# A graph kernel on one core: VectorE's third batch of messages goes ahead of a score, and two normalisations become one

## The chip, the cores and the metric

The kernel runs on one core of a Trainium2 chip. The time is what the device takes for one launch, in microseconds (us). Engines are named as in the profile: PE is TensorE, DVE is VectorE, ACT is ScalarE, POOL is GpSimd, SP is SyncE.

## The reference, cut to what matters

There are 6250 nodes of 256 features and 100,000 edges (src, dst), sorted by dst. Four parts follow each other: a graph attention of two layers, a mixture of experts over all nodes, a sparse graph sum, and a second mixture of experts with routes for each token.

```python
# an attention layer (8 heads of 32), run twice
q, k, v = (h @ W).reshape(n, H, 32)
e = sum(q[dst] * k[src], -1) / sqrt(32)
a = exp(e - segment_max(e, dst)[dst])
alpha = a / (segment_sum(a, dst)[dst] + 1e-09)
agg = segment_sum(v[src] * alpha[:, :, None], dst)
h = layer_norm(agg @ Wo + h, g, b)

# the last part: normalised once plainly, once with gamma and beta
x = x + L1_ffn(_layernorm(x))
#   in L1_ffn: xn = (x - mu) * rsqrt(var + 1e-5) * gamma + beta
#              logits = xn @ Wr + br; top 2 of 8 experts; gelu(xn @ W1[e] + b1[e]) @ W2[e] + b2[e]
```

## The kernel before, in words

Everything is in fp32 on 128 partitions. The nodes lie in tiles of 128, NT = 50 tiles with one spare, in large buffers in SBUF (`rows_a`, `rows_b`, `rows_c`). A part of the work is a `Block`, with a program for each engine; the engines meet at its end.

**Attention** (`attention`, from L936 on, run for both layers). The edges are cut into 832 items of 128 edges, four items are a batch (208 in a layer), and four batches are a block (BLOCKS = 52). Three blocks make a round, because the ring of gathered rows holds three blocks; a loop runs over the rounds, and the 52nd block is written out behind it. The engines' programs for each block k are these.

- GpSimd (L966) gathers for each item the rows of K and V of 128 source nodes from HBM into the ring.
- TensorE spreads the ranks of the nodes (`node_distance` L1088, `edge_distance` L1095), which ScalarE turns into one-hot matrices (L1009, L1015). `expand` (L1104) multiplies the one-hot matrix by the Q rows, so that each edge has the Q of its target in PSUM. `turn_scores` (L1128) transposes the block's scores, `turn_ends` (L1132, L1133) and `carry_columns` (L1138) help the maximum of a segment over the block's edges, `turn_weights` (L1144 to L1148) puts the weights back. `add_up` (L1118, with a zero matmul L1121 behind each) sums the messages of a batch by target node; ScalarE copies finished sums out (L1023).
- VectorE works in the order that `phase` at the end of `attention` gives: `local_max` (L1243, L1244), score of batch 4k+4, `carry` (L1253 to L1261), score of 4k+5, `merge` (L1267 to L1272), score of 4k+6, `rescale_sums` (L1279, L1281), then messages 4k and 4k+1, score 4k+7, messages 4k+2 and 4k+3. A `score` is a product (L1212, counts `multiplied`) and a reduction (L1217, counts `reduced`); a `message` (L1226, counts `messages`) multiplies the gathered V rows by the weights, in place.
- TensorE's order in block k, in four quarters q: spread, (q = 2: transposed weights), for q < 2 the sum of batch 4k+q-2, (q = 0: ends, q = 1: carry columns), the first half of the expand of batch 4k+q+5, (q = 3: transposed scores of block k+1), its second half, for q >= 2 the sum of batch 4k+q-2. So in q = 3 come the first half of expand(4k+8), `turn_scores` of block k+1, the second half, and the sum of batch 4k+1.

The waits that matter to the change: `expand` of batch b waits until `multiplied` is b, because it writes the bank of PSUM that the product of batch b-1 reads; `turn_scores` waits for all four reductions of its block; `add_up` waits for the messages of its own batch. The tables and ranks come over SP's queue, well ahead.

**Normalisation** (`layer_norm`, L402). VectorE takes the statistics of the 50 tiles (L392), seven small operations on 128x50 give the variance (L430 to L436), ScalarE takes the root with LN_EPS as its bias (L464), VectorE the reciprocal (L439). Then each tile is scaled: by VectorE (L445) and ScalarE (L469) where there is no gamma, else by ScalarE alone, with gamma and beta multiplied and added by VectorE behind it (L455, L456). It is called eight times. Ahead of the routes of the last part it is called twice in a row: "ln_x3" without gamma from `rows_c` to `rows_a`, and "ln_tok" in `rows_a` with gamma and beta.

Of the kernel before, what the change touches and what calls it, by code (L numbers as in the profile page):

```python
# [18 lines left out]
ALU = mybir.AluOpType  # L19
ACT = mybir.ActivationFunctionType  # L20
# [3 lines left out]
N, D, E = 6250, 256, 100000  # L24
# [29 lines left out]
LN_EPS = 1e-5  # L54
# [7 lines left out]
def bc(ap, shape):  # L62

    return ap.broadcast_to(shape)
# [325 lines left out]
def row_stats(v, c, src, t, taken):  # L390

    v.bn_stats(c.stats[:, bass.ds(t * 6, 6)], src[:, bass.ds(t * D, D)]).then_inc(taken, 1)  # L392

def tiles_of_ten(eng, first, count, body):

    with eng.Fori(first // 10, (first + count) // 10) as i:
        for u in range(10):
            body(i * 10 + u)

def layer_norm(c, src, dst, name, have_stats=False, gamma=None, beta=None, add_to=None):  # L402

    nc = c.nc
    by_vector = 0 if gamma is not None else NT // 5 * 3
    if gamma is not None:
        gb, bb = c.scores[:, 0:D], c.scores[:, D:2 * D]  # L410
    CH = 5
    with Semaphores(nc) as s:
        taken, step, rooted, var_ready, ready, applied, normed, loaded = (
            s.sem(f"{name}_{n}") for n in ("stats", "step", "root", "var", "ready", "applied", "normed", "loaded"))
        with nc.Block() as block:
            if gamma is not None:
                @block.sync
                def _(sp):
                    sp.dma_start(gb, row_bc(gamma)).then_inc(loaded, 16)
                    sp.dma_start(bb, row_bc(beta)).then_inc(loaded, 16)  # L420

            @block.vector
            def _(v):
                do = Chain(v, step)
                if not have_stats:
                    tiles_of_ten(v, 0, NT, lambda t: row_stats(v, c, src, t, taken))
                    v.wait_ge(taken, NT)
                st = c.stats[:, :].rearrange("p (t k) -> p k t", k=6)
                tmp = c.small[:, 0:NT]
                do(v.tensor_tensor(c.mean[:, :], st[:, 1, :], st[:, 4, :], ALU.add))  # L430
                do(v.tensor_scalar(c.mean[:, :], c.mean[:, :], 0.5, None, ALU.mult))
                do(v.tensor_tensor(tmp, st[:, 1, :], st[:, 4, :], ALU.subtract))
                do(v.tensor_tensor(tmp, tmp, tmp, ALU.mult))
                do(v.tensor_tensor(c.rstd[:, :], st[:, 2, :], st[:, 5, :], ALU.add))
                do(v.scalar_tensor_tensor(c.rstd[:, :], tmp, D / 4.0, c.rstd[:, :], ALU.mult, ALU.add))
                do(v.tensor_scalar(c.rstd[:, :], c.rstd[:, :], 1.0 / D, None, ALU.mult))  # L436
                v.sem_inc(var_ready, 1)
                v.wait_ge(rooted, 1)
                do(v.reciprocal(c.rstd[:, :], c.rstd[:, :]))  # L439
                do(v.scalar_tensor_tensor(c.nbias[:, :], c.mean[:, :], -1.0, c.rstd[:, :], ALU.mult, ALU.mult))  # L440
                v.sem_inc(ready, 1)

                def apply(t):
                    at, col = bass.ds(t * D, D), bass.ds(t, 1)
                    v.tensor_scalar(dst[:, at], src[:, at], c.mean[:, col], c.rstd[:, col], ALU.subtract,  # L445
                                    ALU.mult).then_inc(applied, 1)
                if gamma is None:
                    tiles_of_ten(v, 0, by_vector, apply)
                    v.wait_ge(applied, by_vector)
                    return  # L450
                v.wait_ge(loaded, 32)
                for t in range(0, NT, CH):
                    v.wait_ge(normed, t + CH)
                    rows, shape = rows3(dst)[:, t:t + CH, :], [P, CH, D]
                    do(v.tensor_tensor(rows, rows, bc(gb.unsqueeze(1), shape), ALU.mult))  # L455
                    do(v.tensor_tensor(rows, rows, bc(bb.unsqueeze(1), shape), ALU.add))  # L456
                    if add_to is not None:
                        to = rows3(add_to)[:, t:t + CH, :]
                        do(v.tensor_tensor(to, to, rows, ALU.add))

            @block.scalar
            def _(a):
                a.wait_ge(var_ready, 1)
                a.activation(c.rstd[:, :], c.rstd[:, :], ACT.Sqrt, bias=c.eps_col[:, 0:1]).then_inc(rooted, 1)  # L464
                a.wait_ge(ready, 1)

                def apply(t):
                    at, col = bass.ds(t * D, D), bass.ds(t, 1)
                    a.activation(dst[:, at], src[:, at], ACT.Identity, bias=c.nbias[:, col],  # L469
                                 scale=c.rstd[:, col]).then_inc(normed, 1)  # L470
                tiles_of_ten(a, by_vector, NT - by_vector, apply)
                a.wait_ge(normed, NT - by_vector)
# [458 lines left out]
def within(i, per, n, low, high):  # L931

    return not isinstance(i, int) or low <= i * per + n < high

def attention(c, name):  # L936
# [4 lines left out]
    with Semaphores(nc) as s:  # L941
# [16 lines left out]
        with nc.Block() as block:  # L958
# [244 lines left out]
            def _(v):  # L1203
                do = Chain(v, step)
# [16 lines left out]
                def message(i, n):  # L1221
                    blk = i * ROUND + n // 4
                    v.wait_ge(weights, blk * 2 + 1 + n % 4 // 2)
                    rows = r.batch(n)
                    value = rows[:, :, D:KV].rearrange("p i (h k) -> p i h k", k=DK)
                    v.tensor_tensor(value, value, bc(rows[:, :, KV:SLOT].unsqueeze(3), [P, BATCH, H, DK]),  # L1226
                                    ALU.mult).then_inc(messages, 1)

                def chain(blk, k):
                    done = [0]  # L1230

                    def link(ins):
                        done[0] += 1
                        ins.then_inc(step, 1)
                        v.wait_ge(step, blk * STEPS + setup + done[0])
                    return link
# [59 lines left out]
                def phase(i, k):  # L1296
                    blk = i * ROUND + k
                    ahead = within(i, ROUND, k + 1, 0, BLOCKS)
                    link = chain(blk, k)
                    local_max(i, k, link)  # L1300
                    if ahead:
                        score(i, 4 * k + 4)
                    carry(blk, k, link)
                    if ahead:
                        score(i, 4 * k + 5)
                    merge(blk, k, link)
                    if ahead:
                        score(i, 4 * k + 6)
                    if within(i, ROUND, k, 1, BLOCKS):
                        rescale_sums(blk)  # L1310
                    message(i, 4 * k)
                    message(i, 4 * k + 1)
                    if ahead:
                        score(i, 4 * k + 7)
                    message(i, 4 * k + 2)
                    message(i, 4 * k + 3)
                rounds(v, phase)
                v.wait_ge(messages, BATCHES)

# [108 lines left out]
def rows3(ap, tiles=NT):  # L1428
    return ap[:, 0:tiles * D].rearrange("p (t d) -> p t d", d=D)

def row_bc(ap):

    return ap.rearrange("(a n) -> a n", a=1).broadcast_to([P, ap.shape[0]])
# [1084 lines left out]
def build(nc, x, src, dst, L0_gnn_Wq, L0_gnn_Wk, L0_gnn_Wv, L0_gnn_Wo, L0_gnn_ln_g, L0_gnn_ln_b, L0_gnn_w1, L0_gnn_b1,  # L2519
# [3 lines left out]
    with ExitStack() as ctx:  # L2523
        c = Core(nc, ctx)
# [31 lines left out]
        with ExitStack() as memory:  # L2556
            c.rows_room(memory, "sage")
            c.scores_room(memory, "sage")
            layer_norm(c, c.rows_a, c.rows_a, "ln_ffn", True, L0_ffn_gamma, L0_ffn_beta, c.rows_c)
            say(c, "x2")  # L2560
            layer_norm(c, c.rows_c, c.rows_a, "ln_x2")
            sage_products(c, L1_gnn_W_self, L1_gnn_W_neigh)
            edge_sums(c, c.k_dram[:, :], False, "sage_sum")
            add_neighbours(c)
            say(c, "x3")
            layer_norm(c, c.rows_c, c.rows_a, "ln_x3")
            layer_norm(c, c.rows_a, c.rows_a, "ln_tok", False, L1_ffn_gamma, L1_ffn_beta)
            gates = memory.enter_context(nc.sbuf_tensor("gates", [P, NT * 8], F32))
            token_routes(c, gates[:, :], L1_ffn_Wr, L1_ffn_br, L1_ffn_W1)
            b1_sb = c.rows_b[:, NE * 2 * HE:NE * 3 * HE]  # L2570
            dispatch(c, gates[:, :], L1_ffn_b2, b1_sb, L1_ffn_b1)
            expert_rows(c, b1_sb, L1_ffn_W2)
            combine(c, out)
# [28 lines left out]
```

## Time and profile before

| | us |
|---|---|
| median of 3 runs | 6211.01 (6207.54 to 6212.33) |
| the profiled execution | 6208.77 |
| its span | 6207.1 |
| DVE busy in the span | 3980.5 (64%) |
| PE busy | 4506.1 (73%) |
| POOL busy | 2846.1 (46%) |
| ACT busy | 2028.5 (33%) |

In the stretch of the first attention layer from 398 to 1537 us the granted clock of TensorE is 1.00, in the second from 1834 to 2995 too. In such a stretch TensorE has a row nearly without gaps, but a mean over it doesn't say what sets a block's length; for that the rows below follow one block in order of time. A row's "idle before" in brackets is the time that the engine did nothing ahead of the instruction, and behind the arrow stands what ended it.

### The profile page before, as it was taken

What the parts mean: (1) busy time and instruction counts of PE and PEld (TensorE: products, weight loads), DVE (VectorE), ACT (ScalarE), POOL (GpSimd) and SP (SyncE); (2) the same over time, 40 slices, a digit from 0 to 9 for tenths busy, and PEclk for the clock granted to TensorE, in tenths of its full rate; (3) what the DMA queues carried; (4) which work ended last, traced back from release to release, by engine and by line L of the source; (5) the groups of instructions that cost most, each with busy time, mean ns of one, the idle gap of its engine ahead of it and who ended that gap; (6) DMA issues with size and microseconds to landing.
All of it is one profiled execution on the core that took longest, in us unless ns stands there. A gap on an engine that the chain in (4) does not pass through costs nothing. (4 is left out here: it accounts for less than half of the span.)

```text
span 6207.1 us, 96224 instructions
## 1 busy us (share of the span) xinstructions
PE 4506.1 (73%) x23436; PEld 3414.0 (55%) x23437; DVE 3980.5 (64%) x7274; ACT 2028.5 (33%) x4727; POOL 2846.1 (46%) x2898
## 2 busy tenths in 40 slices
PE   0589999998689999999769498355556553539990
PEld 0466666666476666666669498344334332416650
DVE  4668888887668888888666566884444446613333
ACT  0135555555315555555333233210000000214430
POOL 0057777775027777777100100027777773151116
PEclk9999999999899999999989699777776675559995
DMA  6467666665347666666400110013333332121114
GB/s 90 138 179 200 191 189 191 191 191 150 102 146 202 195 192 190 189 190 192 122 15 0 55 51 2 20 55 104 104 104 102 102 104 55 53 102 61 62 53 124
DMA packets 352869, 738.20 MB, mean 119 GB/s; under 512 B 75533, under 2 KB 193809, under 8 KB 352477
## 3 DMA queue, kind: packets, MB, share of 16 engines
q0 software_dynamic: 189824, 588.23, 33.0%
q1 hardware_dynamic: 162782, 146.70, 8.3%
q8 instruction: 137, 2.24, 0.2%
q14 instruction: 126, 1.03, 0.1%
HBM read 634.25 MB, written 100.43 MB: 118 GB/s over the span
## 5 line engine op out<-in xcount | busy, mean ns | idle before, releaser
L966 POOL DMA_INDIRECT rows_a<-kv_scratch,att_idx x848 | 863.6, 1018 | 923.6 <-issue 554.4
L728 POOL DMA_INDIRECT rows_a<-k_scratch,sage_sum_idx x832 | 802.6, 965 | 856.0 <-issue 851.7
L966 POOL DMA_INDIRECT rows_c<-kv_scratch,att_idx x816 | 878.1, 1076 | 268.6 <-issue 242.9
L1424 PE MATMUL ps<-rows_a 128*128 128x258 f32 x1664 | 624.4, 541 | 461.0 <-DMA rows_a<-k_scratch,sage_sum_idx 305.3
L1104 PE MATMUL ps<-attention_rows_b,att_work 128*128 x3328 | 851.1, 396 | 53.9 <-DVE att_work L1212 36.7
L1023 ACT ACTIVATE attention_rows_b<-ps x1664 | 650.9, 391 | 588.4 <-PE ps L1118 412.7
L1424 PEld LDWEIGHTS ps<-rows_a 128*128 128x128 f32 x1664 | 423.9, 267 | 661.3 <-DVE sage_rows_b L1402 398.8
L1402 DVE TENSOR_TENSOR sage_rows_b<-sage_rows_b,ps 128x258 f32 x832 | 352.7, 424 | 569.5 <-PE ps L1424 376.0
L1104 PEld LDWEIGHTS ps<-attention_rows_b,att_work 128*128 128x128 f32 x3328 | 598.2, 192 | 169.4 <-issue 94.3
L1118 PE MATMUL ps<-rows_a,att_work 128*128 128x264 f32 x1696 | 514.7, 430 | 62.9 <-issue 51.7
L1118 PE MATMUL ps<-rows_c,att_work 128*128 128x264 f32 x1632 | 505.1, 429 | 35.9 <-issue 30.1
L1217 DVE TENSOR_REDUCE att_work<-att_work 128x32 f32<-128x1024 f32 x416 | 508.2, 1222 | 14.3
L1009 ACT ACTIVATE att_work<-ps,att_one_col 128x512 f32<-128x512 f32 x416 | 285.1, 685 | 311.0 <-PE ps L1088 307.1
L712 ACT ACTIVATE sage_sum_idx<-src_idx 128x8 uint32 (+1 forms) x106 | 22.0, 208 | 1058.4 <-PE ps L1424 1043.7
L1118 PEld LDWEIGHTS ps<-rows_a,att_work 128*128 128x128 f32 x1696 | 257.4, 191 | 173.9 <-issue 107.6
L1121 PE MATMUL ps<-att_zeros 128*128 128x1 bf16 x1664 | 279.8, 168 | 55.3 <-ACT attention_rows_b L1023 44.8
L1608 ACT ACTIVATE ffn_raw<-ps,ffn_b 128x256 f32<-128x256 f32 x400 | 190.1, 475 | 370.3 <-PE ps L569 370.3
L1118 PEld LDWEIGHTS ps<-rows_c,att_work 128*128 128x128 f32 x1632 | 244.8, 189 | 116.5 <-issue 66.4
L1212 DVE TENSOR_TENSOR att_work<-ps,rows_a 128x1024 f32<-128x1024 f32 x212 | 257.6, 1215 | 58.8 <-PE ps L1104 42.2
L1121 PEld LDWEIGHTS ps<-att_zeros 128*128 128x128 bf16 x1664 | 161.8, 97 | 241.2 <-issue 201.3
L1015 ACT ACTIVATE att_work<-ps,att_one_col 128x512 f32<-128x512 f32 x416 | 282.9, 680 | 8.6 <-PE ps L1095 8.5
L1212 DVE TENSOR_TENSOR att_work<-ps,rows_c 128x1024 f32<-128x1024 f32 x204 | 248.4, 1217 | 30.1 <-issue 19.1
(395 smaller groups left out, 9371.3 us busy)
## 6 DMA issues: line engine op xcount, KB each, us to landing
kv_scratch<-rows_c SPq DMA_DIRECT2D x100, 256.0 KB
rows_a<-kv_scratch,att_idx POOLq DMA_INDIRECT x848
slot_in<-rows_c SPq DMA_DIRECT2D x1, 13568.0 KB
rows_a<-slot_in SPq DMA_DIRECT2D x106, 128.0 KB
slot_out<-rows_a POOLq DMA_DIRECT2D x106, 128.0 KB
rows_a<-k_scratch,sage_sum_idx POOLq DMA_INDIRECT x832, 2.8
rows_c<-kv_scratch,att_idx POOLq DMA_INDIRECT x816
h_scratch<-rows_a SPq DMA_DIRECT2D x2, 6400.0 KB
```

The lines of the kernel that those rows point to most:

```text
L728: pool.indirect_dma_start(ring[:, slot, 0:D], None, table, bass.IndirectOffsetOnAxis(ap=idx[:, slot:slot + 1], axis=0)).then_inc(landed[sl ...
L966: pool.indirect_dma_start(r.halves[h][:, u, 0:KV], None, c.kv_dram[:, :], bass.IndirectOffsetOnAxis(ap=idx[:, slot:slot + 1], axis=0)).the ...
L1009: a.activation(r.st[n % 2].rearrange("p i n -> p (i n)"), c.ps[:, ST_PS:ST_PS + 512], ACT.Relu, bias=c.one_col[:, 0:1], scale=-1.0).then_i ...
L1015: a.activation(r.s[n % 2].rearrange("p i n -> p (i n)"), c.ps[:, S_PS:S_PS + 512], ACT.Relu, bias=c.one_col[:, 0:1], scale=-1.0).then_inc( ...
L1023: a.activation(c.rows_b[:, bass.ds(at[u], QW)], c.ps[:, bass.ds(in_bank(c, at[BATCH + u]), QW)], ACT.Copy).then_inc(copied, 1)
L1104: mm = pe.matmul(c.ps[:, u * D:(u + 1) * D], r.st[n % 2][:, u, :], c.rows_b[:, QW:][:, bass.ds(at[u], D)], start=True, stop=True)
L1118: pe.matmul(c.ps[:, bass.ds(in_bank(c, at[u]), QW)], r.s[n % 2][:, u, :], rows[:, u, D:SLOT], start=False, stop=True, skip_group_check=Tru ...
L1121: pe.matmul(c.ps[:, bass.ds(in_bank(c, at[BATCH + u]), 1)], c.zeros[:, :], c.zeros[:, 0:1], start=True, stop=True)
L1212: v.tensor_tensor(r.prod.rearrange("p (i n) -> p i n", i=BATCH), c.ps[:, 0:BATCH * D].rearrange("p (i n) -> p i n", i=BATCH), r.batch(n)[: ...
L1217: v.tensor_reduce(r.score[n // 4 % ROUND].rearrange("p (h i) -> p i h", h=H)[:, j:j + BATCH, :], r.prod.rearrange("p (i h k) -> p i h k", ...
L1402: v.tensor_tensor(to, to, ps, ALU.add).then_inc(added, 1)
L1424: mm = pe.matmul(c.ps[:, to:to + nw], s_buf[:, q, u, :], rhs, start=True, stop=True)
```

## The change

In VectorE's program the third message of a block (batch 4k+2) is issued ahead of the score of the next block's fourth batch (4k+7), not behind it. At the routes the two normalisations become one: the variance v of the rows becomes v + eps * v + eps * eps, which is what the two roots in a row come to. In all normalisations LN_EPS is added by VectorE where 1/D is multiplied, and ScalarE's root has no bias.

```diff
@@ layer_norm(..., normed_twice=False)
-                do(v.tensor_scalar(c.rstd[:, :], c.rstd[:, :], 1.0 / D, None, ALU.mult))
+                if normed_twice:
+                    do(v.tensor_scalar(c.rstd[:, :], c.rstd[:, :], 1.0 / D, None, ALU.mult))
+                    do(v.tensor_scalar(tmp, c.rstd[:, :], LN_EPS, LN_EPS * LN_EPS, ALU.mult, ALU.add))
+                    do(v.tensor_tensor(c.rstd[:, :], c.rstd[:, :], tmp, ALU.add))
+                else:
+                    do(v.tensor_scalar(c.rstd[:, :], c.rstd[:, :], 1.0 / D, LN_EPS, ALU.mult, ALU.add))
...
-                a.activation(c.rstd[:, :], c.rstd[:, :], ACT.Sqrt, bias=c.eps_col[:, 0:1]).then_inc(rooted, 1)
+                a.activation(c.rstd[:, :], c.rstd[:, :], ACT.Sqrt).then_inc(rooted, 1)
@@ attention, VectorE's phase
                     message(i, 4 * k)
                     message(i, 4 * k + 1)
+                    message(i, 4 * k + 2)
                     if ahead:
                         score(i, 4 * k + 7)
-                    message(i, 4 * k + 2)
                     message(i, 4 * k + 3)
@@ build
-            layer_norm(c, c.rows_c, c.rows_a, "ln_x3")
-            layer_norm(c, c.rows_a, c.rows_a, "ln_tok", False, L1_ffn_gamma, L1_ffn_beta)
+            layer_norm(c, c.rows_c, c.rows_a, "ln_tok", False, L1_ffn_gamma, L1_ffn_beta, normed_twice=True)
```

## Rows read from the trace of the kernel before

**Rows 1.** Timeline of PE: start, duration, line; transposed scores, blocks 1 and 50 of layer 2.

```profile
1854.65 0.27 PE L1128 MATMUL ps<-ident,att_work 128*128 128x128 f32 x1
...
2972.19 0.27 PE L1128 MATMUL ps<-ident,att_work 128*128 128x128 f32 x1
```

**Rows 2.** Timeline of DVE, one block of layer 1.

```profile
928.69 0.28 DVE L1255 COPY att_work<-ps 1x128 f32<-1x128 f32 x1 [1.87 <-PE ps L1133]
...
934.50 0.16 DVE L1267 COPY att_work<-ps 128x2 f32<-128x2 f32 x1 [1.24 <-PE ps L1138]
...
936.47 1.22 DVE L1212 TENSOR_TENSOR att_work<-ps,rows_c 128x1024 f32<-128x1024 f32 x1 [0.32 <-issue]
...
938.87 0.42 DVE L1279 TENSOR_TENSOR ps<-ps,att_work 128x256 f32 x1
...
939.27 2.35 DVE L1226 TENSOR_TENSOR rows_a<-rows_a 128x1024 f32<-128x1024 f32 x2
941.54 1.22 DVE L1212 TENSOR_TENSOR att_work<-ps,rows_c 128x1024 f32<-128x1024 f32 x1
942.79 1.22 DVE L1217 TENSOR_REDUCE att_work<-att_work 128x32 f32<-128x1024 f32 x1
943.93 2.35 DVE L1226 TENSOR_TENSOR rows_a<-rows_a 128x1024 f32<-128x1024 f32 x2
946.19 0.41 DVE L1243 TENSOR_TENSOR_SCAN att_work<-att_work 128x128 f32<-128x128 bf16 x1
```

**Rows 3.** Timeline of PE, the same block.

```profile
934.39 1.99 PE L1104 MATMUL ps<-attention_rows_b,att_work 128*128 x8
...
937.94 1.99 PE L1104 MATMUL ps<-attention_rows_b,att_work 128*128 x8 [0.30 <-DVE att_work L1212]
940.68 0.71 PE L1118 MATMUL ps<-rows_a,att_work 128*128 128x264 f32 x2 [0.75 <-issue]
...
943.38 1.13 PE L1104 MATMUL ps<-attention_rows_b,att_work 128*128 x4
944.34 0.27 PE L1128 MATMUL ps<-ident,att_work 128*128 128x128 f32 x1
...
945.32 0.65 PE L1118 MATMUL ps<-rows_a,att_work 128*128 128x264 f32 x2
```

**Rows 4.** Waits of PE, 1856 to 2974 us: total us, times, longest.

```profile
PE ps L1118 <- issue: 38.7, 61, 0.8
PE ps L1121 <- ACT attention_rows_b L1023: 21.8, 50, 0.6
```

**Rows 5.** Timelines of DVE and PE at layer 1's last transposed scores.

```profile
1535.50 1.22 DVE L1217 TENSOR_REDUCE att_work<-att_work 128x32 f32<-128x1024 f32 x1
...
1536.78 0.33 PE L1128 MATMUL ps<-ident,att_work 128*128 128x128 f32 x1 [0.76 <-DVE att_work L1217]
1537.65 0.71 PE L1118 MATMUL ps<-rows_c,att_work 128*128 128x264 f32 x2 [0.54 <-issue]
```

**Rows 6.** Timeline of ACT, the copy of the scores in the block of rows 2.

```profile
944.65 0.28 ACT L1029 ACTIVATE att_work<-ps 128x128 f32<-128x128 f32 x1
```

**Rows 7.** POOL's gathers: two of its timeline, and idle time, 1856 to 2974 us.

```profile
942.86 0.95 POOL L966 DMA_INDIRECT rows_c<-kv_scratch,att_idx  x1 [0.31 <-issue]
944.12 1.84 POOL L966 DMA_INDIRECT rows_c<-kv_scratch,att_idx  x1 [0.30 <-issue]
...
  ACT att_idx L1003: 51.7, 46
```

**Rows 8.** Timeline of DVE at the routes: ln_x3 up to the start of ln_tok.

```profile
5232.49 16.43 DVE L392 BATCH_NORM_STATS2 stats<-rows_c  x50 [1.24 <-PEq L148]
...
5249.24 0.19 DVE L431 TENSOR_SCALAR mean<-mean 128x50 f32<-128x50 f32 x1
5249.47 0.25 DVE L432 TENSOR_TENSOR small<-stats 128x50 f32<-128x50 f32 x1
...
5263.39 16.43 DVE L392 BATCH_NORM_STATS2 stats<-rows_a  x50 [1.26 <-PEq L148]
```

More of the change, by code:

```diff
@@ L399, in tiles_of_ten, with layer_norm @@
             body(i * 10 + u)
-def layer_norm(c, src, dst, name, have_stats=False, gamma=None, beta=None, add_to=None):
+def layer_norm(c, src, dst, name, have_stats=False, gamma=None, beta=None, add_to=None,
+               normed_twice=False):
     nc = c.nc
```

## The prediction, made before the changed kernel was run

> **What bounds the kernel now.** I first looked at the times between the same instruction of successive blocks, since the diff touches a loop that runs 52 times in each attention layer. The transposition of a block's scores (TensorE, L1128) comes every 22.81 us: from 1854.65 to 2972.19 there are 49 periods, 1117.54 / 49 [rows 1]. The reader is to see how even this is: something in the block sets it, and no transfer that comes late.
>
> Next, VectorE's timeline of one block [rows 2]. Its "idle before" column shows where it waits: 1.87 us ahead of L1255 for the transposed ends (L1133), 1.24 us ahead of L1267 for the carry columns (L1138), 0.32 us ahead of the product at L1212. All three are waits for TensorE. Between L1212 at 936.47 and the scan L1243 at 946.19 it never waits. Then TensorE's timeline of the same block [rows 3]: it waits for VectorE at 937.94 (0.30 us, product L1212) and at 940.68 (0.75 us, called "issue", but the instruction is the block's first sum, which needs the first message: 939.27 + 1.22 = 940.49). After that it doesn't wait for VectorE again up to the next block's 934.39. The table of TensorE's waits over 1118 us of layer 2 agrees [rows 4]: L1118 38.7 us in 61 waits, nearly all this one, and L1121 21.8 us for ScalarE's copies, which themselves follow TensorE's sums.
>
> So a block is a ring of two stretches. From the carry columns through the product of batch 4k+6, its reduction, the rescaling and the first message, VectorE sets the pace. From the first message on (940.68) TensorE does: sum of batch 4k, spread, first half of expand(4k+8), transposed scores, second half, sums, ends, expand, sum, carry columns. What is added in either stretch makes every block longer; VectorE's slack lies in the second stretch only.
>
> **Edit 1, the order of message 4k+2 and score 4k+7.** No instruction is added or removed. What moves is the product L1212 and the reduction L1217 of batch 4k+7, one message later. On VectorE the pair of messages starts at 939.27 and the product at 941.54 [rows 2], so one message costs (941.54 - 939.27) / 2 = 1.13 us from start to start. The product will start 1.13 later, at 942.67 in this block, the reduction end at 942.79 + 1.22 + 1.13 = 945.14, and the last message still end by 946.28, so that the scan stays at 946.19 if its scores are there.
>
> The Trainium skill (VectorE: DVE Perf Modes, The DRAIN you can't avoid) says that the next Vector operation doesn't start until the pipe is empty. By that the shift would be the message's whole 1.22 us and the answer 9 us longer (0.09 x 102); the trace has two messages in 2.35 us, not 2.44 [rows 2], and I go by the trace.
>
> Who waits for the moved pair? In `expand`, batch 4k+8 needs `multiplied` of 4k+7, and `turn_scores` needs `reduced` of 4k+7. Both lie on TensorE's stretch, right behind the first sum:
> - Expand(4k+8) starts at 943.38 without a wait [rows 3]; the product ends at 941.54 + 1.20 = 942.74. From the end of a product to an expand that waits for it I read 937.94 - (936.47 + 1.22) = 0.25. New start: 942.67 + 1.20 + 0.25 = 944.12, 0.74 later.
> - The transposition is at 944.34 [rows 3], 0.33 behind the reduction's end at 944.01. How close it can follow is shown at the end of layer 1, where no expand lies ahead of it: reduction end 1535.50 + 1.22 = 1536.72, transposition 1536.78, put down to L1217, so 0.06 [rows 5]. New: 945.14 + 0.06 = 945.20, which is 0.86 later; the expand half alone would allow 944.12 + 0.96 = 945.08. The reduction decides.
 Today the sum starts 0.98 behind the transposition (945.32 - 944.34) with four expand matmuls between [rows 3]; at the layer's end it starts 0.87 behind it with none between, 0.54 of this called "issue" [rows 5]. The cost is not shown in this combination. Below: 0, if the expand half covers the reading. Above: 0.29, if the four matmuls need 0.4 of issue ahead of the 0.87 (an estimate of a tenth each). I take 0.10, nearer to the low end, because the two rows differ by only 0.11.
>
> What might absorb it: nothing on TensorE's way to the carry columns waits for something with a clock of its own [rows 4]. Small irregular delays of TensorE's own that lie between the first sum and the transposition are swallowed from now on; I put them at 0.03 (an estimate: this block took 3.66 between the two, 944.34 - 940.68, and runs without one). So 0.86 + 0.10 - 0.03 = 0.93 us in each of 50 blocks of a layer. The 51st transposition already stands at the reduction [rows 5], so it takes the whole 1.13. The 52nd block has no score ahead. Sum: 2 x (50 x 0.93 + 1.13) = 95.3 us.
>
> What is not on the path: message 4k+2 comes earlier, at 941.54 where it was at 943.93. It is needed by the sum of 4k+2, which starts after the sum of 4k+1 (945.32 and later): it was ready by 943.93 + 1.22 = 945.15 already, so there is nothing to win. Its weights were copied before the first message. ScalarE's copy of the scores starts 944.65 - 944.34 = 0.31 behind the transposition and takes 0.28 [rows 6]: 945.20 + 0.59 = 945.79, before VectorE's scan at 946.19, with 0.40 of cover left. If that is gone, VectorE's scan and product come later, but 1.87 us of idle time stand behind them.
>
> GpSimd issues a gather each 0.95 + 0.30 us, and one of 1.84 when messages run (the one at 944.12, beside the pair that starts at 943.93), and over 49 blocks it waits for its indices only 51.7 us in 46 waits [rows 7]: it has about 1.1 us per block to spare. Three messages in a row can hold it for one message more, +1.13, the single one no longer than today's pair; the block grows by 0.93 at the same time, so it stays just off the path.
>
> **Edit 2, one normalisation at the routes.** The block of ln_x3 runs from the first statistics at 5232.49 to the first statistics of ln_tok at 5263.39: 30.90 us in which nothing else runs, and it goes whole [rows 8]. In the block that stays two operations on 128x50 are added: a TENSOR_SCALAR (0.19) and a TENSOR_TENSOR (0.25), with some 0.03 each of gap (5249.47 - 5249.24 - 0.19 = 0.04), so 0.51. The multiplication by 1/D in the other seven takes an addition along in the same operation, and Sqrt loses its bias operand: nothing shown, between -0.1 and +0.1 us in all. The two loads of gamma and beta come earlier and aren't waited for. Gain 30.90 - 0.51 = 30.4 us.
>
> **Sum.** The profiled execution took 6208.77 us (span 6207.1 and 1.7 around it). 6208.8 + 95.3 - 30.4 = 6273.7; the median of the three runs, 6211.01, is 0.04% above the profiled one, and I leave that out: 6273 us. Between the bounds: 0.74 per block (only the expand half decides) gives 75.5 - 30.4, so 6254; 1.15 (0.86 + 0.29) gives 117.3 - 30.4, so 6296.
>
> **Rivals.**
> 1. The shift is hidden, only the routes count: 6208.8 - 30.4 = 6178, faster. Mechanism: VectorE's own sum of work sets the block, and that sum is unchanged; its place would be the waits at L1255 and L1267, its price -30.4. For it: from 936.47 to 946.19 VectorE never idles. Against: it idles 1.87 + 1.24 us in the block, each time for TensorE [rows 2], and the transposition has only 0.33 - 0.06 = 0.27 of slack. It decides if less than 30.4 / 102 = 0.30 us per block gets through. Chance 0.06.
> 2. The two edits cancel: 0.2 to 0.4 per block gets through, 6199 to 6219. It needs half of 0.86 absorbed, for instance by ScalarE's pacing of L1121 (21.8 us in all [rows 4], 0.4 per block). But those copies move with TensorE. Chance 0.04.
> 3. GpSimd takes over. Sixteen gathers of 1.25 make 20.0, and messages of 3.48 and 1.22 in which none advances make it 24.7, where my block would be 22.81 + 0.93 = 23.74; the kernel would take about 100 x 0.96 = 96 more, 6370. Against: by the same reading today's two pairs of 2.35 would make 24.7, and the period is 22.81. This is what the Trainium skill (SBUF — State Buffer, SBUF: two separate sides) says in its strict form: the two engines share a port pair, and the loser blocks for the whole instruction. Chance 0.02.
> 4. The reading of places costs more than 0.29, or TensorE's longer waits let its granted clock fall in places: 6300 to 6330. Chance 0.08.
>
> **How the numbers follow.** The forecast (6250 to 6300) has 0.80. Of the range's two tenths left out about 0.12 lie below and 0.08 above; the range is 6245 to 6300. A change under 0.2% (12 us) can't be told from none here. Faster (below 6199): rival 1, 0.06. Same: rival 2, 0.04. Slower: the rest, 0.90.
>
> **What would show it.** In the changed profile the transposition L1128 is put down to VectorE's reduction in nearly all blocks and follows its end by 0.06; the period is 23.6 to 23.9; VectorE's wait ahead of L1255 grows from 1.87 to about 2.8 while that ahead of L1267 stays; VectorE's busy time in attention is the same. At the routes one set of 50 statistics is gone. I am wrong if the period stays at 22.8, or if GpSimd's waits for indices vanish and its gathers set the block.

## The result, and the profile after

The changed kernel takes 6292.48 us (median of 4 runs, 6288.39 to 6298.58) against 6209.27 of the kernel before: ratio 1.0134, 95% interval 1.0117 to 1.0152, so 83 us slower. Forecast were 6273 us and a range of 6245 to 6300. The profiled execution took 6288.39 us, its span 6286.7.

Lines of the kernel after stand 6 further down (L1128 is L1134, L1212 is L1218, L1226 is L1232). The first view is TensorE's timeline at the same two transpositions of layer 2 as [rows 1]: start, duration, line.

```profile
1914.95 0.33 PE L1134 MATMUL ps<-ident,att_work 128*128 128x128 f32 x1
...
3086.92 0.33 PE L1134 MATMUL ps<-ident,att_work 128*128 128x128 f32 x1
```

The 49 periods are now (3086.92 - 1914.95) / 49 = 23.92 us, where they were 22.81. Next, VectorE's timeline of a block, which answers to [rows 2]; in brackets the idle time before, and what ended it.

```profile
932.10 0.28 DVE L1261 COPY att_work<-ps 1x128 f32<-1x128 f32 x1 [3.02 <-PE ps L1139]
...
937.99 0.16 DVE L1273 COPY att_work<-ps 128x2 f32<-128x2 f32 x1 [1.24 <-PE ps L1144]
...
942.80 3.49 DVE L1232 TENSOR_TENSOR rows_c<-rows_c 128x1024 f32<-128x1024 f32 x3
946.21 1.22 DVE L1218 TENSOR_TENSOR att_work<-ps,rows_a 128x1024 f32<-128x1024 f32 x1
947.46 1.22 DVE L1223 TENSOR_REDUCE att_work<-att_work 128x32 f32<-128x1024 f32 x1
948.60 1.22 DVE L1232 TENSOR_TENSOR rows_c<-rows_c 128x1024 f32<-128x1024 f32 x1
949.73 0.42 DVE L1249 TENSOR_TENSOR_SCAN att_work<-att_work 128x128 f32<-128x128 bf16 x1
```

And TensorE's timeline of the same block, which answers to [rows 3].

```profile
944.22 0.71 PE L1124 MATMUL ps<-rows_c,att_work 128*128 128x264 f32 x2 [0.75 <-issue]
...
947.68 1.12 PE L1110 MATMUL ps<-attention_rows_b,att_work 128*128 x4 [0.62 <-ACT att_work L1015]
948.74 0.33 PE L1134 MATMUL ps<-ident,att_work 128*128 128x128 f32 x1
948.94 1.13 PE L1110 MATMUL ps<-attention_rows_b,att_work 128*128 x4
949.94 0.71 PE L1124 MATMUL ps<-rows_c,att_work 128*128 128x264 f32 x2
```

ScalarE's copy of these scores, as [rows 6]:

```profile
949.10 0.28 ACT L1035 ACTIVATE att_work<-ps 128x128 f32<-128x128 f32 x1 [0.96 <-PE ps L1134]
```

The reader is to see three things. The transposition (948.74) follows the reduction's end (947.46 + 1.22 = 948.68) by 0.06, as at the layer's end in [rows 5]; the profile writes no wait beside it, because the modelled end of the matmuls ahead of it covers the gap. The expand ahead of it has a wait that the page puts down to ScalarE's L1015, but the product ended at 946.21 + 1.22 = 947.43, and the expand starts 0.25 behind that, where the prediction put an expand that waits for a product. In the code the one-hot matrix of this expand is made one quarter earlier, by the L1015 ahead of this one. So the name in the brackets is wrong, and the distance tells; the run "late reduction" below confirms it. And VectorE still runs without a gap from 942.80 to 949.73, while its wait at L1261 has grown from 1.87 to 3.02: it does the same work and waits longer.

GpSimd's waits between 1915 and 3087 us, and two gathers beside the run of three messages, answer to [rows 7].

```profile
POOL rows_a L972 <- ACT att_idx L1009: 42.5, 35, 1.8
POOL rows_c L972 <- ACT att_idx L1009: 14.9, 13, 1.6
```

```profile
942.97 1.86 POOL L972 DMA_INDIRECT rows_c<-kv_scratch,att_idx  x1 [0.30 <-issue]
945.14 1.96 POOL L972 DMA_INDIRECT rows_c<-kv_scratch,att_idx  x1 [0.30 <-issue]
```

Two gathers are now held for an extra 0.9 to 1.0 us each in such a run, and still GpSimd waits 57.4 us for its indices: it doesn't set the block.

At the routes one set of statistics is left, with the two added operations behind the old one (VectorE's timeline, as [rows 8]).

```profile
5344.93 16.43 DVE L392 BATCH_NORM_STATS2 stats<-rows_c  x50 [1.24 <-PEq L148]
...
5362.95 0.19 DVE L438 TENSOR_SCALAR rstd<-rstd 128x50 f32<-128x50 f32 x1
5363.17 0.19 DVE L439 TENSOR_SCALAR small<-rstd 128x50 f32<-128x50 f32 x1
5363.40 0.21 DVE L440 TENSOR_TENSOR rstd<-rstd,small 128x50 f32<-128x50 f32 x1
```

To see where in a block the time went, I cut the ring at five instructions and took the mean of each piece over 100 blocks of both layers, from the timelines of TensorE and VectorE. "Sum" is the first matmul of L1118 of a batch, "product" and so on as above. The same cuts serve for the experiments.

| us, mean of 100 blocks | first sum to expand(4k+8) | first sum to transposition | transposition to sum 4k+1 | sum 4k+1 to sum 4k+2 | to carry columns | to rescaling | to first sum | period |
|---|---|---|---|---|---|---|---|---|
| before | 2.73 | 3.69 | 0.98 | 2.91 | 8.39 | 5.01 | 1.82 | 22.79 |
| after | 3.48 | 4.52 | 1.21 | 2.97 | 8.39 | 5.01 | 1.82 | 23.91 |
| order only | 3.47 | 4.52 | 1.21 | 2.97 | 8.39 | 5.01 | 1.82 | 23.92 |
| normalisations only | 2.73 | 3.68 | 0.98 | 2.91 | 8.39 | 5.01 | 1.82 | 22.79 |
| all four messages first | 4.61 | 5.67 | 1.36 | 3.10 | 8.40 | 5.01 | 1.82 | 25.35 |
| early score | 2.73 | 3.69 | 0.98 | 2.87 | 8.39 | 5.01 | 1.82 | 22.75 |
| late reduction | 2.73 | 4.39 | 1.21 | 2.97 | 8.39 | 5.01 | 1.82 | 23.79 |
| transposition late | 3.47 | 5.29 | 0.11 | 3.65 | 8.23 | 5.01 | 1.82 | 24.10 |
| places ahead | 3.47 | 4.52 | 1.16 | 2.87 | 8.39 | 5.01 | 1.82 | 23.78 |
| first message early | 2.73 | 3.70 | 1.24 | 2.97 | 8.39 | 4.85 | 1.83 | 22.98 |
| the same, place read ahead | 2.73 | 3.69 | 1.24 | 2.97 | 8.40 | 4.47 | 1.83 | 22.60 |
| normalisations, places ahead | 3.38 | 4.34 | 0.98 | 2.87 | 8.38 | 5.01 | 1.82 | 23.39 |
| both reads ahead | 3.37 | 4.34 | 0.98 | 2.87 | 8.38 | 4.47 | 1.83 | 22.86 |

(A period is the sum of all columns but the first, to 0.01.) Of the 1.12 us that a block grew, 0.83 lie between the first sum and the transposition, 0.23 between that and the next sum, 0.06 behind it, and nothing in the rest.

### The profile page after: what moved, and what is told of

Its sections match the earlier page's. It is cut to its first block and busy times, and to the rows that moved or that the text cites. A ratio compares the mean times of both kernels' runs of the same rounds, so it can differ in the third digit from the quotient of the medians.

```text
span 6286.7 us, 95865 instructions
## 1 busy us (share of the span) xinstructions
PE 4547.3 (72%) x23436; PEld 3411.2 (54%) x23437; DVE 3944.1 (63%) x7187; ACT 2014.1 (32%) x4706; POOL 2938.9 (47%) x2898
## 5 line engine op out<-in xcount | busy, mean ns | idle before, releaser
L972 POOL DMA_INDIRECT rows_a<-kv_scratch,att_idx x848 | 900.0, 1061 | 935.4 <-issue 555.5
L972 POOL DMA_INDIRECT rows_c<-kv_scratch,att_idx x816 | 940.4, 1152 | 273.0 <-issue 242.0
L1430 PE MATMUL ps<-rows_a 128*128 128x258 f32 x1664 | 610.7, 531 | 469.5 <-DMA rows_a<-k_scratch,sage_sum_idx 324.7
L1110 PE MATMUL ps<-attention_rows_b,att_work 128*128 x3328 | 866.1, 399 | 115.9 <-ACT att_work L1015 64.9
L1015 ACT ACTIVATE att_work<-ps,att_one_col 128x512 f32<-128x512 f32 x416 | 284.8, 685 | 310.7 <-PE ps L1094 307.0
L1218 DVE TENSOR_TENSOR att_work<-ps,rows_a 128x1024 f32<-128x1024 f32 x212 | 257.7, 1216 | 59.0 <-PE ps L1110 42.5
L1218 DVE TENSOR_TENSOR att_work<-ps,rows_c 128x1024 f32<-128x1024 f32 x204 | 248.6, 1219 | 29.8 <-issue 18.9
```

The lines of the kernel that those rows point to most:

```text
L972: pool.indirect_dma_start(r.halves[h][:, u, 0:KV], None, c.kv_dram[:, :], bass.IndirectOffsetOnAxis(ap=idx[:, slot:slot + 1], axis=0)).the ...
L1015: a.activation(r.st[n % 2].rearrange("p i n -> p (i n)"), c.ps[:, ST_PS:ST_PS + 512], ACT.Relu, bias=c.one_col[:, 0:1], scale=-1.0).then_i ...
L1110: mm = pe.matmul(c.ps[:, u * D:(u + 1) * D], r.st[n % 2][:, u, :], c.rows_b[:, QW:][:, bass.ds(at[u], D)], start=True, stop=True)
L1218: v.tensor_tensor(r.prod.rearrange("p (i n) -> p i n", i=BATCH), c.ps[:, 0:BATCH * D].rearrange("p (i n) -> p i n", i=BATCH), r.batch(n)[: ...
L1430: mm = pe.matmul(c.ps[:, to:to + nw], s_buf[:, q, u, :], rhs, start=True, stop=True)
```

## The experiments

The experiments ran on three chips, which took 6200.6 to 6202.7 us for the kernel before. So a run is compared with the kernel before on its own chip, and with a run on another chip by the two ratios; the expectations were written with 6209.3.

**The two edits apart.** The first kernel has the new order of messages and the old normalisations:

```diff
                     message(i, 4 * k + 1)
+                    message(i, 4 * k + 2)
                     if ahead:
                         score(i, 4 * k + 7)
-                    message(i, 4 * k + 2)
```

> The kernel before with the message order of the change alone, all eight normalisations as they were. If the edits are independent and the transposition of the scores waits for the moved reduction: 6292.5 + 30.4 = 6323 us, the period of an attention block 23.91 us as in the kernel after. If a part of the slowdown came from the normalisations or from code that moved: nearer to 6293, at a period that is the same.

Measured: 6321.58 us, ratio 1.0197 (1.0180 to 1.0214), so +121 us against an expected +114. The pieces are those of the kernel after to 0.01 us. The second has the new normalisations and the old order:

```diff
-            layer_norm(c, c.rows_c, c.rows_a, "ln_x3")
-            layer_norm(c, c.rows_a, c.rows_a, "ln_tok", False, L1_ffn_gamma, L1_ffn_beta)
+            layer_norm(c, c.rows_c, c.rows_a, "ln_tok", False, L1_ffn_gamma, L1_ffn_beta, normed_twice=True)
```

> The kernel after with VectorE's old order of messages: the edit of the normalisations alone. 30.90 us of the block less 0.51 for two operations: 6209.3 - 30.4 = 6179 us, period of an attention block 22.79 as before. Rival, that later stages give some of it back (another phase of TensorE's clock at the routes): 6185 to 6200.

Measured: 6171.29 us, ratio 0.9954 (0.9938 to 0.9971), so -29.3 us against -30.4, at the old period. +121 and -29 make +92, the change has +83; the intervals (some 10 us each way) allow this. So the edits are independent, and the slowdown is the order's alone.

**Two messages more, or one less, ahead of the score.** First all four messages ahead of it:

```diff
                     message(i, 4 * k + 2)
+                    message(i, 4 * k + 3)
                     if ahead:
                         score(i, 4 * k + 7)
-                    message(i, 4 * k + 3)
```

> The kernel after with message 4k+3 too ahead of score 4k+7. If the ring through the transposition sets the block, one more message of 1.13 us stands in it and nothing absorbs it: 101 x 1.13 = +114, 6406 us, period 25.04. If VectorE's total of work or the gathers had set the block from a threshold on, the second step would cost another amount than the first: the work of VectorE is the same in all orders, so nothing more, 6293.

Measured: 6440.51 us, ratio 1.0383 (1.0362 to 1.0404), +240 on the kernel before. That is (1.0383 - 1.0134) x 6201 = 154 us on the kernel after, where 114 were expected. The first sum to transposition grew by 1.15, the one message as expected. The rest, 0.28 per block in the mean, comes behind the transposition, where nothing was expected. It doesn't lie in all blocks.
```profile
850.92 1.33 PE L1110 MATMUL ps<-attention_rows_b,att_work 128*128 x4 [1.84 <-DVE att_work L1218]
852.05 0.42 PE L1134 MATMUL ps<-ident,att_work 128*128 128x128 f32 x1
852.26 1.91 PE L1110 MATMUL ps<-attention_rows_b,att_work 128*128 x4
853.97 1.08 PE L1124 MATMUL ps<-rows_a,att_work 128*128 128x264 f32 x2
```

```profile
852.00:853.00 1.00, 1.00 (x4) 0.89 (x4) 0.12 (x1) 0.28 (x1) 0.88 (x1) 0.50 0.65 156
```

Four expand matmuls take 1.91 us here and 1.13 in the kernel after. Ahead of the fall TensorE had waited 1.84 us for the product, where the kernel after waits 0.62. The other 79 blocks wait about as long (mean 1.76) without a fall; what picks the 21 is not shown. 21 x (26.48 - 25.05) = 30 us, and with the 114 this makes 144 of the 154; the rest is within the intervals. VectorE's total of work is the same, so it isn't what sets the block; the rival's 6293 is out.

Then the score one message earlier:

```diff
                     message(i, 4 * k)
-                    message(i, 4 * k + 1)
                     if ahead:
                         score(i, 4 * k + 7)
+                    message(i, 4 * k + 1)
```

> The normalisations changed, and score 4k+7 moved the other way: ahead of message 4k+1. The product and the reduction are ready 1.13 us earlier than in the order before. The theory says that TensorE then sets the transposition alone, as it did before with 0.27 us to spare: the period stays at 22.79 and the time at 6179 us (within 6). Rival, that TensorE waited for the reduction already in the kernel before: up to 1.13 us per block back, down to 6065.

Measured: 6167.55 us, ratio 0.9945 (0.9929 to 0.9962), 4 us below the normalisations alone and within their interval. With the reduction 1.13 us earlier the transposition stays at 3.69 behind the first sum. So in the kernel before TensorE set it, with some slack in the reduction, and the step outward moves the transposition by 0.83 while the step inward moves it by nothing. GpSimd's waits in this run, 1856 to 2950 us:

```profile
POOL rows_c L972 <- ACT att_idx L1009: 4.6, 15, 0.3
POOL rows_a L972 <- ACT att_idx L1009: 1.5, 5, 0.3
```

Three messages in a row at a period of 22.75 take nearly all of GpSimd's spare time: 6.1 us of waits, where the kernel before has 51.7 [rows 7]. At the period of 23.9 the same run of messages leaves 57.4.

**Which wait is it, the product's or the reduction's?** The product goes back ahead of message 4k+2, the reduction stays behind it:

```diff
                     message(i, 4 * k + 1)
-                    message(i, 4 * k + 2)
                     if ahead:
-                        score(i, 4 * k + 7)
+                        product(i, 4 * k + 7)
+                    message(i, 4 * k + 2)
+                    if ahead:
+                        reduction(i, 4 * k + 7)
```

> The kernel after, but only the reduction of 4k+7 stands behind message 4k+2; its product stands ahead of it, as before the change. No three messages run in a row. If the transposition's wait for the reduction is what costs, nearly all of it stays: the reduction ends only 0.11 us earlier than in the kernel after, so 6292.5 - 11 = 6282 us. If the wait of expand for the product, or GpSimd held up by three messages in a row, is what costs: back to about 6179.

Measured: 6276.13 us, ratio 1.0117 (1.0100 to 1.0134), +73 on the kernel before; expected was +73. VectorE's and TensorE's timelines of one block:

```profile
939.75 1.22 DVE L1218 TENSOR_TENSOR att_work<-ps,rows_a 128x1024 f32<-128x1024 f32 x1
940.88 1.22 DVE L1238 TENSOR_TENSOR rows_c<-rows_c 128x1024 f32<-128x1024 f32 x1
942.02 1.22 DVE L1225 TENSOR_REDUCE att_work<-att_work 128x32 f32<-128x1024 f32 x1
```

```profile
941.59 1.12 PE L1110 MATMUL ps<-attention_rows_b,att_work 128*128 x4
943.29 0.33 PE L1134 MATMUL ps<-ident,att_work 128*128 128x128 f32 x1 [0.57 <-DVE att_work L1225]
943.49 1.13 PE L1110 MATMUL ps<-attention_rows_b,att_work 128*128 x4
944.50 0.71 PE L1124 MATMUL ps<-rows_c,att_work 128*128 128x264 f32 x2
```

Expand(4k+8) is back at 2.73 behind the first sum and waits for nothing, the transposition waits for the reduction (now the profile says so), and nine tenths of the slowdown are still there. The product's wait cost nothing in the kernel after, and neither did three messages in a row, which this order doesn't have.

**The transposition behind both halves of expand.**

```diff
-                        if q == 3 and within(i, ROUND, k + 1, 0, BLOCKS):
-                            turn_scores(blk + 1, k + 1)
                         if ahead:
                             expand(i, u, at_q, 1)
+                        if q == 3 and within(i, ROUND, k + 1, 0, BLOCKS):
+                            turn_scores(blk + 1, k + 1)
```

> The kernel after with one change on TensorE: the transposed scores of the next block come behind both halves of expand(4k+8). TensorE then waits only for the product (its start stays 3.46 behind the first sum), and the sum of 4k+1 comes at 3.46 + 0.96 + 0.11 + 0.87 = 5.40 instead of 4.52 + 1.21 = 5.73 behind it: 0.33 less in a block, 6292.5 - 33 = 6260 us. If the wait for the reduction cost nothing beside that for the product: 6292.

Measured: 6310.80 us, ratio 1.0174 (1.0157 to 1.0191): 25 us slower than the kernel after, where 33 less were expected. The first part came as written: the sum of 4k+1 stands 5.29 + 0.11 = 5.40 behind the first sum. But the way from there to the sum of 4k+2 grew from 2.97 to 3.65. ScalarE's and TensorE's timelines show who is late:

```profile
950.68 0.28 ACT L1035 ACTIVATE att_work<-ps 128x128 f32<-128x128 f32 x1 [1.67 <-PE ps L1134]
951.43 0.39 ACT L1029 ACTIVATE attention_rows_b<-ps  x1 [0.47 <-PE ps L1124]
```

```profile
950.37 0.27 PE L1134 MATMUL ps<-ident,att_work 128*128 128x128 f32 x1
950.48 0.68 PE L1124 MATMUL ps<-rows_c,att_work 128*128 128x264 f32 x2
...
951.95 0.17 PE L1127 MATMUL ps<-att_zeros 128*128 128x1 bf16 x1 [0.24 <-ACT attention_rows_b L1029]
...
954.13 0.71 PE L1124 MATMUL ps<-rows_c,att_work 128*128 128x264 f32 x2 [0.30 <-issue]
```

ScalarE copies the scores first and the sums behind them. With the transposition right ahead of the sums, its copy of the scores (950.68) runs into the time of the sums, the copies of sums start later, and TensorE waits for them. VectorE's scan waits 0.38 us for the scores too, which costs nothing. My expectation had left ScalarE's queue out.

**Places read ahead.** `add_up` reads eight places from SBUF into registers of TensorE's sequencer. Here those of the sum of 4k+1 are read ahead of expand(4k+8):

```diff
                             at_q = places_of(pe, c, i * RB + u, 0, 1)
+                        at_sum = places_of(pe, c, i * RB + g, 2, 2) if q == 3 else None
+                        if ahead:
                             expand(i, u, at_q, 0)
...
-                            add_up(i, g)
+                            add_up(i, g, at_sum)
```

> The kernel after, TensorE reads the places for the sum of 4k+1 ahead of expand(4k+8), so ahead of its wait for the reduction. If the reading of places behind the wait is what stretched transposition to sum from 0.98 to 1.21 us, that comes back: 0.23 x 100 = 23 us less, 6270. If the stretch is from something else (operands behind a wait start later anyway): 6292, or some us more, because the reading now delays expand.

Measured: 6278.68 us, ratio 1.0122 (1.0105 to 1.0139). That is 7 us less than the kernel after, where 23 less were expected, with intervals that overlap; the pieces show -0.05 from transposition to sum and -0.10 to the next. So of the 0.23 us the places are 0.05. The other 0.18 are in the matmuls: the first behind the transposition starts 0.20 behind it (948.94 - 948.74) where it was 0.11, and four of them take a tenth longer (1.13 against 1.03). I can say that this goes with a TensorE that waited at the transposition: both numbers are there in every order in which it does, and in the kernel before, "normalisations only", "early score" and the next run, where it doesn't wait, they are 0.11 and 1.03. The two runs that take the first message early, further down, stand between (0.13 and 1.11, means of 100 blocks); there the reduction ends some 0.11 ahead of the transposition. It isn't the clock, which is 1.00 in both layers of the kernel before and the kernel after. What in the engine makes it was not tested.

The same edit on the kernel with the normalisations alone:

> The kernel with the normalisations alone and TensorE's reading of the places for the sum of 4k+1 put ahead of expand(4k+8). In the kernel after, this took 0.05 off transposition to sum and 0.10 off the way to the next sum. If that came from the reading as such: the same 0.1 here, 5 to 15 us below the kernel with the normalisations alone. If it needs a TensorE that waits at the transposition: no change against it (0.995 of before).

Measured: 6230.89 us, ratio 1.0045 (1.0029 to 1.0060): 56 us slower than without it, where 0 to 15 less were expected. Expand(4k+8) starts 3.38 behind the first sum and not 2.73: the reading of eight places, 0.65 us, now stands ahead of an expand that had its operands ready. Where it was, it cost nothing that shows; I take it that it ran while the matmuls of expand were still in TensorE's queue. In the kernel after the same 0.65 lay under the wait for the product, and so it did no harm there. Both expectations were mine to get wrong from the same idea, that an earlier read is free.

**A first message that starts earlier.** If the ring is right, time is to be had in VectorE's stretch between the carry columns and the first message: message 4k doesn't need the reduction of 4k+6, which stands ahead of it.

```diff
                     if ahead:
-                        score(i, 4 * k + 6)
+                        product(i, 4 * k + 6)
                     if within(i, ROUND, k, 1, BLOCKS):
                         rescale_sums(blk)
                     message(i, 4 * k)
-                    message(i, 4 * k + 1)
-                    message(i, 4 * k + 2)
                     if ahead:
+                        reduction(i, 4 * k + 6)
                         score(i, 4 * k + 7)
+                    message(i, 4 * k + 1)
+                    message(i, 4 * k + 2)
                     message(i, 4 * k + 3)
```

> The normalisations changed, and another order on VectorE: product 4k+6, rescaling, message 4k, reduction 4k+6, score 4k+7, messages 4k+1 to 4k+3. The first message, which starts TensorE's stretch, then waits for the weights instead of the reduction: about 0.62 us earlier. The reduction of 4k+7 ends 3.45 behind the first sum's start, in time; message 4k+1 is ready some 0.15 late for its sum. So 0.47 us less in each block: 6179 - 48 = 6131 us, period 22.3. If what was freed is lost to the late message or to ScalarE's copies: 6170 to 6185.

Measured: 6190.86 us, ratio 0.9981 (0.9971 to 0.9990), 17 us slower than the normalisations alone. The late message costs 0.26 as roughly foreseen, but the rescaling came only 0.16 earlier, not 0.62. VectorE's and ScalarE's timelines:

```profile
944.66 0.43 DVE L1291 TENSOR_TENSOR ps<-ps,att_work 128x256 f32 x1 [1.01 <-ACT att_work L1050]
```

```profile
943.95 0.20 ACT L1050 ACTIVATE att_work<-ps 128x8 f32<-128x8 f32 x1
```

The factors were there at 943.95 + 0.20 = 944.15, the rescaling started half a microsecond later. In `rescale_sums` VectorE waits for the factors, and then reads from SBUF where the sums lie. In the kernel before that wait was always over when VectorE came to it. So the read goes ahead of the wait:

```diff
+                    at = in_bank(c, places_of(v, c, blk * 4, 2, 1)[0])
                     v.wait_ge(r_ready, blk + 1)
                     v.wait_ge(summed, blk * BLOCK)
-                    at = in_bank(c, places_of(v, c, blk * 4, 2, 1)[0])
```

> The order of VectorE that takes the first message early, and VectorE reads the place of the sums that it rescales ahead of its wait for ScalarE's copy of the factors, not behind it. In the run without this, the rescaling started 0.5 us behind the end of that copy (944.66 against 943.95 + 0.20). If the reading of the place filled this half microsecond, it is hidden now: period 22.98 - 0.46 = 22.5, some 46 us less than that run, about 27 below the kernel with the normalisations alone. If it was something else (the semaphore, the copy's true end): no change against that run, 0.998 of the kernel before.

```profile
952.83 0.43 DVE L1291 TENSOR_TENSOR ps<-ps,att_work 128x256 f32 x1 [0.63 <-ACT att_work L1050]
```

```profile
952.50 0.20 ACT L1050 ACTIVATE att_work<-ps 128x8 f32<-128x8 f32 x1
```

Measured: 6152.67 us, ratio 0.9918 (0.9904 to 0.9931). The distance from the factors to the rescaling is 0.13 instead of 0.51, the period 22.60 (expected 22.5), and the kernel 39 us below the one without this line. It is the fastest here: 48 us below the kernel before, some 134 below the kernel after, and about 22 below the normalisations alone, whose interval it just misses (0.9931 against 0.9938).

> Both readings of places ahead of their waits, with the first message early. If the two gains are independent: the first of these runs less 5 to 15 us. Message 4k+1 is late for its sum by 0.26 us in this order, and this hides a reading of places behind it on TensorE, so I expect the low end, 0 to 8 us.

Measured: 6180.00 us, ratio 0.9965 (0.9951 to 0.9978): 27 us more than the run without TensorE's read ahead, and not 0 to 8 less. The read delays expand by 0.64 us (2.73 to 3.37), where it was 0.65 on the normalisations alone. But here 0.36 comes back: message 4k+1 is no longer late for its sum (1.24 to 0.98), and the next sum follows 0.10 sooner (2.97 to 2.87). That leaves 0.26 us in each block, half of what the read cost there.

## Why the prediction was right

The direction, the place and the mechanism held; one term was too small.

- **The ring of two stretches** held. From the carry columns to the first sum nothing changed (5.01 + 1.82 in both kernels), everything happened on TensorE's stretch, and the early score shows that VectorE's order doesn't matter there until the reduction comes too late.
- **The reduction decides, 0.86 us later, less 0.03 swallowed**: 0.83 measured (3.69 to 4.52). The late reduction confirms that it is this wait and not the product's. Expand was put 0.74 later and came 0.75 later (2.73 to 3.48); the prediction has its product end after 1.20 us where the row says 1.22, which decides nothing.
- **The 0.06 and the 0.25** from VectorE's end to TensorE's start came back in the kernel after as they were read in [rows 2], [rows 3] and [rows 5].
- **The cost behind the transposition, taken at 0.10** between bounds of 0 and 0.29, is the term that was mis-sized. It measured 0.23 to the next sum and 0.06 more behind it, 0.29 together: the upper bound. The name was wrong as well: of the 0.23 the places are about 0.05, and the matmuls behind the wait 0.18; the 0.06 is gone with the places read ahead (2.97 to 2.87). 100 x 0.19 = 19 us, which is what separates the forecast's +64 from the measured +83. So the time came out 8 us under the top of the range.
- **The sum of attention**: 95.3 forecast, 113 to 115 measured. From the first transposition of layer 1 to the last of layer 2 the profile has 2618.2 us before, 2731.3 with the order alone and 2733.5 after.
- **The routes**: -30.4 forecast, -29.3 measured.
- **Edits at nothing.** The scores came in time for VectorE's scan: of the cover of 0.40, 949.73 - (949.10 + 0.28) = 0.35 was left. GpSimd stayed off the path as said, though only because the block grew: "early score" leaves it 6 us of waits.
- **What would show it**: the wait at L1261 grew to about 2.9 to 3.0 (said: 2.8), the period is 23.9 (said: 23.6 to 23.9), the wait at L1273 stayed at 1.24. That the profile would put the transposition down to the reduction in nearly all blocks was wrong: it does so in four, and only the distance of 0.06 tells.
- **The rivals.** Hidden (6178) and cancelling (6209) are out by the order alone at +121. GpSimd taking over is out by its waits. Rival 4's price, more than 0.29 behind the wait, was reached at its edge and not passed. Its other half, a granted clock that falls in TensorE's longer waits, didn't come in the kernel after (1.00 in both layers); one message further it did, in 21 of 100 blocks of "all four messages first". So the mechanism is real and was one step away. The chances have a slip: rivals 3 and 4 lie above 6300 and have 0.10 together, where the text gives 0.08.

## What to carry to other kernels

When engines hand a block round in a ring, an instruction that moves is priced by who waits for what moves back, not by whether the engine that runs it is idle elsewhere: here VectorE waited 3.1 us (1.87 + 1.24) for TensorE in each block, and a message of 1.13 us put ahead of the score still cost 1.12. That the two numbers are nearly the same is chance: 0.83 is the message less the slack, 0.29 came on top behind the wait. The slack is in the distance between the last operand's end and its reader's start (0.33 against the 0.06 of a reader that waits), and it is read from one block in order of time. A longer wait can also cost more than its length: with all four messages first it brought TensorE's clock down in a fifth of the blocks. A read of a register from SBUF cost little or nothing where it stood before and under the wait for the product, and its full length ahead of work that was ready or behind a wait that ended last.

## What the runs showed of the hardware that was not expected

- Reading eight places into TensorE's registers takes 0.65 us when it isn't covered (expand at 3.38 instead of 2.73 behind the first sum), and reading one place on VectorE behind its wait cost 0.38 (0.51 to 0.13).
- Behind a wait at the transposition TensorE's fp32 matmuls come slower at a granted clock of 1.00: the first starts 0.20 behind the transposition instead of 0.11, four take 1.13 instead of 1.03.
- With all four messages first the granted clock fell to 0.50 in 21 of 100 blocks, 0.4 to 1.7 us after the end of an idle stretch of TensorE of 1.7 to 1.9 us, and such a block took 26.48 us instead of 25.05. In no other run here did it leave 1.00 in an attention block.
- A gather that GpSimd issues beside messages is held by about 0.9 to 1.0 us (1.86 and 1.96 against 0.95), and a run of three messages can hold two in a row. In the kernel after 295 of the 296 gathers that start while a message runs take over 1.2 us, and none of the 1295 others.
